# Softmax probabilities transposed in 128-key blocks, and two layer normalisations moved to ScalarE

**Trace summary.** One profiled execution on the slowest core, in us unless ns is written; L12 is line 12 of the kernel. 1 busy time (PEld: TensorE's weight loads), 2 busy tenths in 40 slices (PEclk: granted clock), 3 DMA queues, 4 the chain that ended last, 5 costly groups with the idle time before them and its releaser, 6 DMA issues.

```text
span 517.6 us, 8478 instructions
## 1 busy us (share of the span) xinstructions
PE 465.6 (90%) x2882; PEld 372.0 (72%) x2882; DVE 329.0 (64%) x719; ACT 182.6 (35%) x272; POOL 116.2 (22%) x179
## 2 busy tenths in 40 slices
PE   4898989999998999899999989998979895799981
PEld 3667768977986898689769878986877573355650
DVE  1965575296658847874866588468765541356783
ACT  2232255334434541553344345425522331122210
POOL 3114201040023011202400240113053002523234
PEclk9998999998999999999989999999998995599985
DMA  8801010001011010201010110000010010321100
GB/s 291 272 1 42 0 42 1 1 22 41 1 42 61 2 39 3 61 0 41 20 41 0 41 60 1 20 20 20 0 41 22 1 42 20 90 74 41 41 0 22
DMA packets 15769, 20.42 MB, mean 39 GB/s; under 512 B 2745, under 2 KB 11457, under 8 KB 15618
## 3 DMA queue, kind: packets, MB, share of 16 engines
q1 hardware_dynamic: 14592, 17.72, 10.3%
q0 software_dynamic: 576, 1.31, 1.0%
q10 hardware_dynamic: 578, 1.10, 0.7%
HBM read 13.57 MB, written 6.82 MB: 39 GB/s over the span
## 4 chain that ended last, share of the span: by engine, by line
PE 66%; issue 8%; ACT 6%; DVE 5%; POOL 2%; DMA 1%; DVEq 0%; ACTq 0%; POOLq 0%
PE psum_a L326 15%; PE psum_b L326 12%; PE psum_features L326 8%; PE psum_c L326 7%; PE psum_probs_t L487 5%; PE psum_scores L326 5%; PE psum_features L1480 3%; ACT phi L712 2%; PE psum_features L438 2%; ACT phi L715 2%; PE psum_scores L1480 2%; PE psum_a L1506 1%; PE psum_b L1506 1%; PE psum_b L454 1%; ACT x2T L693 1%
## 5 line engine op out<-in xcount | busy, mean ns | idle before, releaser
L326 PE MATMUL psum_b<-vcur,prT 77*128 77x96 f32 x512 | 66.4, 273 | 0.0
L326 PEld LDWEIGHTS psum_b<-vcur,prT 77*128 77x128 f32 x512 | 62.6, 192 | 2.7 <-ACT prT L693 2.3
L693 ACT ACTIVATE prT<-psum_probs_t 77x512 f32<-77x512 f32 x64 | 37.9, 593 | 64.7 <-PE psum_probs_t L487 64.2
L846 DVE TENSOR_REDUCE fmax<-psum_features 128x16 f32<-128x1024 f32 x32 | 39.1, 1221 | 6.9 <-PE psum_features L326 6.7
L326 PE MATMUL psum_features<-projbd,qk 64*128 64x256 f32 x256 | 36.3, 402 | 5.6 <-DVE phi L859 4.0
L487 PE MATMUL psum_probs_t<-cst,pr 128*77 128x128 f32 x256 | 39.8, 277 | 0.6 <-ACT pr L719 0.6
L859 DVE TENSOR_TENSOR phi<-psum_features,shift 128x1024 f32<-128x1024 f32 x32 | 39.2, 1224 | 1.1
L326 PEld LDWEIGHTS psum_a<-va,phi 128*128 128x128 f32 x256 | 31.6, 191 | 11.2 <-issue 10.6
L326 PE MATMUL psum_features<-xT,weights 128*128 128x256 f32 x128 | 33.1, 406 | 5.1 <-DMA xT<-in_xT 5.1
L326 PE MATMUL psum_a<-va,phi 128*128 128x96 f32 x256 | 34.8, 279 | 3.1 <-ACT phi L715 3.1
L712 ACT ACTIVATE phi<-phi 128x1024 f32<-128x1024 f32 x32 | 33.5, 1048 | 11.3 <-DVE phi L859 11.3
(11 more groups left out here) (212 smaller groups left out, 853.8 us busy)
## 6 DMA issues: line engine op xcount, KB each, us to landing
xT<-in_xT SPq DMA_DIRECT2D x8, 256.0 KB, 2.8
xrow<-in_x SPq DMA_DIRECT2D x8, 256.0 KB, 3.0
w<-in_w_units SPq DMA_DIRECT2D x8, 256.0 KB, 2.7
x_rows<-x SPq DMA_DIRECT2D x8, 256.0 KB, 2.1
y_rows<-y SPq DMA_DIRECT2D x8, 256.0 KB, 2.2
out<-x SPq DMA_DIRECT2D x8, 256.0 KB, 2.1
w_units<-in_w_units SPq DMA_DIRECT2D x1, 1024.0 KB
cst<-in_cst ACTq DMA_DIRECT2D x1, 845.0 KB, 6.5
```

The costliest lines, as they stand in the source:

```text
L326: return nc.tensor.matmul(o, l, r, start=start, stop=stop)
L693: return nc.scalar.activation(o, i, ACT.Copy, scale=s)
L846: nc.vector.tensor_reduce(fmax[:, u, :], PX[:].rearrange("p (h m) -> p h m", m=M), AX_X, ALU.max).then_inc(f_max, 1)
```

**Starting point.**

| | before |
|---|---|
| median of 3 executions | 514.86 us (514.75 to 516.48) |
| profiled execution, its own time | 519.4 us |
| its span in the profile | 517.6 us |
| TensorE matmul busy | 465.6 us, 90% of the span |
| TensorE weight load busy | 372.0 us, 72% |
| VectorE busy | 329.0 us, 64% |
| ScalarE busy | 182.6 us, 35% |
| GpSimd busy | 116.2 us, 22% |
| chain that ended last | TensorE 66%, "issue" 8%, ScalarE 6%, VectorE 5% |
| mean granted TensorE clock | 0.944 |

**Reference program.**

```
x1 = layernorm(x + favor_attention(x))                       # 16 heads, 64 features
q, k = rope(heads(x1 @ Wq.T + bq)), rope(heads(ctx @ Wk.T + bk))
attn = softmax(q @ k.T * 16 ** -0.5)                         # 16 heads, 256 x 77 each
x2 = layernorm(x1 + merge(attn @ heads(ctx @ Wv.T + bv)) @ Wo.T + bo)
out = layernorm(x2 + feed_forward(x2))                       # shared, and top-1 of 8 experts for 512 rows
```

**Change tried.** The eight heads' 77 probabilities of a unit (616 columns) are taken as five blocks of 128, the last one padded with zeros, so that a block can hold keys of two or three heads. A batch has 20 transposes in 5 groups, and 20 value products: the five of a unit accumulate on its 136 output columns, the first over all 136 and the others over 68 each. Their right-hand side `vbd` holds each head's values at the rows of its keys and zeros elsewhere. Its zeros and ones are loaded once at the start, and 12 small DMAs a batch put the values in. `prT` holds all 20 blocks. On ScalarE, `x1` and `x2` become one pass per 128 rows with the reciprocal root as a scale and a bias column, which GpSimd makes with two more operations.

```diff
+KC = 5
+HALF = DC * 4 * LK
+GROUPS = 2 * TT * KC // 4
+BLOCK_HEAD = (0, 1, 3, 4, 4)
+BLOCK_WIDE = (8 * DV,) + (4 * DV,) * (KC - 1)
...
+def value_pieces():
+    pieces = []
+    for h in range(8):
+        at = h * LK
+        while at < (h + 1) * LK:
+            i = at // P
+            n = min((h + 1) * LK, (i + 1) * P) - at
+            pieces.append((h, at % P, BLOCK_AT[i] + (h - BLOCK_HEAD[i]) * DV, at - h * LK, n))
+            at += n
+    return pieces
...
-        vcur = sb("vcur", [LK, PADDED])
+        vbd = sb("vbd", [P, DC, VALUES])
         smax = sb("smax", [P, 4, 8])
-        pr = sb("pr", [P, 4, 8 * LK])
-        prT = sb("prT", [LK, 2, 4, P])
+        pr = sb("pr", [P, 4, KC * P])
+        prT = sb("prT", [P, 4 * KC, P])
...
+            def place_values(b):
+                after(sp, av_mm, 4, b - 1, 4)
+                for h, row, at, key, n in PIECES:
+                    values = vx[key:key + n, b, :, h, :] if isinstance(b, int) else \
+                        vx[key:key + n, bass.ds(b, 1), :, h, :].rearrange("k b c e -> k (b c) e")
+                    sp.dma_start(vbd[row:row + n, :, at:at + DK], values).then_inc(vbd_in, 16)
...
             def step(a, b, c):
+                if b is not None:
+                    if isinstance(b, int) and b == 0:
+                        sp.wait_ge(L["vbd"], 16)
+                        sp.wait_ge(pre_act, 1)
+                    if isinstance(b, int) and b == 1:
+                        sp.wait_ge(pre_act, VALUE_EVENTS)
+                    place_values(b)
                 if a is not None and not (isinstance(a, int) and a == B - 1):
                     load_x(a + 1)
                 if c is not None:
+                    after(sp, x2_s, TT, c, TT)
+                    sp.dma_start(x2_dram.rearrange("(b t p) d -> b p t d", b=B, p=P)[c], x2[:]).then_inc(x2_stored, 16)
                     after(sp, y3_sum, TT, c, TT)
                     sp.dma_start(y3_dram.rearrange("(b t p) d -> b p t d", b=B, p=P)[c], y3[:]).then_inc(y3_stored, 16)
                     after(sp, x3_s, TT, c, TT)
                     sp.dma_start(out[c].rearrange("(t p) d -> p t d", p=P), x3[:]).then_inc(out_stored, 16)
-                if b is not None:
-                    after(sp, x2_s, TT, b, TT)
-                    sp.dma_start(x2_dram.rearrange("(b t p) d -> b p t d", b=B, p=P)[b], x2[:]).then_inc(x2_stored, 16)
...
-            def probs_T(b, u, s):
-                n = 2 * u + s
-                if s == 0:
-                    after(pe, s_exp, 4, b, u + 1)
-                if n == 0:
-                    after(pe, pt_out, 8, b - 1, 8)
+            def probs_T(b, g):
+                if g < 4:
+                    after(pe, s_exp, 4, b, g + 1)
+                if g == 0:
+                    after(pe, pt_out, GROUPS, b - 1, GROUPS)
                 else:
-                    after(pe, pt_out, 8, b, n)
+                    after(pe, pt_out, GROUPS, b, g)
                 for j in range(4):
-                    k = 4 * s + j
-                    last = nc.tensor.transpose(PT[0:LK, j * P:(j + 1) * P], pr[:, u, k * LK:(k + 1) * LK], ident)
+                    n = 4 * g + j
+                    last = nc.tensor.transpose(PT[:, j * P:(j + 1) * P], pr[:, n // KC, n % KC * P:(n % KC + 1) * P], ident)
                 last.then_inc(pt_mm, 1)
-            def weigh_values(b, u, s):
-                n = 2 * u + s
-                after(pe, pt_out, 8, b, n + 1)
-                if n == 0:
-                    after(pe, vcur_s, 1, b, 1)
+            def weigh_values(b, u):
+                c = u % 2
+                after(pe, pt_out, GROUPS, b, u + 2)
+                if u == 0:
+                    after(pe, vbd_in, 16 * len(PIECES), b, 16 * len(PIECES))
                     after(pe, qT_out, 1, b, 1)
-                if n == 4:
+                if u == 2:
                     after(pe, o_b, 2, b, 1)
-                for j in range(4):
-                    h = 8 * (u % 2) + 4 * s + j
-                    last = mm(PB[:, h * DV:h * DV + WIDE], prT[:, s, j, :], vcur[:, h * DV:h * DV + WIDE])
+                for i in range(KC):
+                    o = (8 * c + BLOCK_HEAD[i]) * DV
+                    last = mm(PB[:, o:o + BLOCK_WIDE[i]], prT[:, KC * u + i, :],
+                              vbd[:, c, BLOCK_AT[i]:BLOCK_AT[i] + BLOCK_WIDE[i]], i == 0, i == KC - 1)
                 last.then_inc(av_mm, 1)
...
                 if Bb:
-                    probs_T(b, 0, 0)
+                    probs_T(b, 0)
                     scores(b, 1)
                 if A and not first:
                     kv(a, 2)
-                if Bb:
-                    probs_T(b, 0, 1)
                 if A:
                     features(a, 3)
                 if first:
                     kv(a, 2)
-                if Bb:
-                    weigh_values(b, 0, 0)
                 if Cc:
                     after(pe, z_s, 1, c, 1)
                     after(pe, h_act, 2, c, 2)
...
                 if first:
                     pre_values(0)
                     pre_bias()
-                if Bb:
-                    weigh_values(b, 0, 1)
-                    probs_T(b, 1, 0)
-                    scores(b, 2)
                 if Bb and not A:
                     D_.prep_tensor(pe, 5)
                 if A:
                     kv(a, 3)
                 if Bb:
-                    probs_T(b, 1, 1)
-                    weigh_values(b, 1, 0)
+                    probs_T(b, 1)
+                    scores(b, 2)
+                    weigh_values(b, 0)
                 if A:
                     features_T(a, 0)
                 if Bb:
-                    weigh_values(b, 1, 1)
-                    probs_T(b, 2, 0)
-                if Bb:
+                    probs_T(b, 2)
                     scores(b, 3)
-                    probs_T(b, 2, 1)
-                    weigh_values(b, 2, 0)
+                    weigh_values(b, 1)
                 values_in_step_1(7)
                 if Cc:
                     after(pe, stz_s, TT, c, TT)
...
                 if Cc:
                     mm(PC[:, D:2 * D], z[:, P:2 * P], w3c_s[:]).then_inc(c_mm, 1)
                 if Bb:
-                    weigh_values(b, 2, 1)
-                    probs_T(b, 3, 0)
+                    probs_T(b, 3)
                 if Bb and not A:
                     D_.prep_tensor(pe, 6)
                 if A:
                     features_T(a, 1)
                 if Bb:
-                    probs_T(b, 3, 1)
-                    weigh_values(b, 3, 0)
+                    probs_T(b, 4)
+                    weigh_values(b, 2)
...
-                nc.scalar.activation(pr[:, u, :], pr[:, u, :], ACT.Exp, scale=SCALE).then_inc(s_exp, 1)
-            def pt(b, n):
-                s = n % 2
-                after(act, pt_mm, 8, b, n + 1)
-                if n >= 2:
-                    after(act, av_mm, 8, b, n - 1)
-                else:
-                    after(act, av_mm, 8, b - 1, 7 + n)
-                cp(prT[:, s].rearrange("k j t -> k (j t)"), PT[0:LK, :]).then_inc(pt_out, 1)
+                nc.scalar.activation(pr[:, u, 0:HALF], pr[:, u, 0:HALF], ACT.Exp, scale=SCALE).then_inc(s_exp, 1)
+            def pt(b, g):
+                after(act, pt_mm, GROUPS, b, g + 1)
+                after(act, av_mm, 4, b - 1, (4 * g + 3) // KC + 1)
+                cp(prT[:, 4 * g:4 * g + 4].rearrange("p n q -> p (n q)"), PT[:]).then_inc(pt_out, 1)
+            def normalize(b, y, nm, rs, rs_s, x, x_s):
+                after(act, rs_s, 4, b, 4)
+                for t in range(TT):
+                    nc.scalar.activation(x[:, t, :], y[:, t, :], ACT.Identity, scale=rs[:, t:t + 1], bias=nm[:, t:t + 1]).then_inc(x_s, 1)
...
+                    after(act, x1T_mm, 1, b - 1, 1)
+                    after(act, x1b_s, 1, b - 1, 1)
+                    normalize(b, y1, nm1, rs1, rs1_s, x1, x1_s)
                     after(act, xq_mm, 1, b - 1, 1)
                     out_of(b, x1T_mm, 1, 1, x1T[:].rearrange("p t c q -> p (t c q)"), PT[:], x1T_out)
+                if Cc:
+                    after(act, x2T_mm, 1, c - 1, 1)
+                    after(act, x2c_s, 1, c - 1, 1)
+                    after(act, x2_stored, 16, c - 1, 16)
+                    normalize(c, y2, nm2, rs2, rs2_s, x2, x2_s)
...
+                if A:
+                    f_exponent(a, 2)
                 if Bb:
                     pt(b, 0)
-                if A:
-                    f_exponent(a, 2)
-                if Bb:
-                    pt(b, 1)
                     s_exponent(b, 1)
-                if Bb:
-                    pt(b, 2)
                 if first:
                     pre_value(0)
+                if Bb:
+                    pt(b, 1)
                 if A:
                     f_exponent(a, 3)
                 if Bb:
-                    pt(b, 3)
                     s_exponent(b, 2)
                 if A:
                     ft(a, 0)
                 if Bb:
```

(105 more changed lines are left out.)

**Forecast.** TensorE was taken to set the pace mid-kernel. Six middle steps gaining about 1.7 us each and the first and last batch about 3 us made 16 us, less perhaps 1 us for the longer load: 499 us, range 484 to 511.

**After the run.** Slower: a run takes 1.2% more time than it did.

| | before | after |
|---|---|---|
| median of 4 executions | 515.67 us (514.75 to 519.30) | 522.79 us (521.92 to 522.83) |
| ratio, with its interval | | 1.0121 (1.0069 to 1.0173) |
| span of the profiled execution | 517.6 us | 521.0 us |
| TensorE matmul busy | 465.6 us | 447.6 us |
| mean granted TensorE clock | 0.944 | 0.926 |

The kernel became slower by 1.2%, and the interval leaves out 1. The profiled execution of before lay 4 us above its median, so the two traces differ by only 3.4 us.

A forecast was written before the change was run, and what follows sets the result against it.

The forecast's parts named there:

- The sum: Whole kernel: six middle steps gain about 1.7 us each, first and last batch about 3 us; 16 us in all.
- The block form saves about 3.8 us of TensorE work a batch: TensorE's value products and transposes: 10.5 us a batch falls to about 6.6 us, saving some 3.8 us, 30 us over eight.
- Width hardly matters for the products: TensorE records: 0.109 us at 96 columns, 0.110 us for a 128-column transpose; 136-column products only a little dearer.
- x2's passes delay the first key-value products of the linear attention by 1.4 us a step, and the third block of transposes waits 0.7 us: Six middle steps: ScalarE normalises x2 before copying va, charged 1.4 us a step; third transposes follow their scores, charged 0.7 us.
- the unlikely case: Six middle steps: granted TensorE clock sinks, say 0.98 to 0.90, costing 21 us, ending near 520 us; slower given 0.08.
- The strongest slower case: Narrower products and the extra wait sink TensorE's clock in six steps, costing 21 us, near 520 us; slower given 0.08.
- The first and the last batch gain 3 us each: First and last batch, outside the six middle steps: a gain of about 3 us each, within 16 us in all.

**Why the prediction was wrong.**

The forecast was 499 us, faster; measured were 522.79 us against 515.67, slower. **The main cause is the normalisation of x2 on ScalarE.** With that alone put back on VectorE the changed kernel took 504.82 us, 18 us less; with x1 alone put back it took 521.67 us; with both put back 502.91 us.

Where the time lies, in the profiled executions. A middle step is one that holds all three stages of the pipeline; there are six, with two steps ahead of them, two behind them, and the experts last. A slow stretch is a run of products on TensorE at the lower of its two clock levels. "Waits filled" is the changed kernel with ten products that nobody reads put into two waits of each middle step; it changes nothing elsewhere.

| us | before | after | block form alone | waits filled | x2 back on VectorE |
|---|---|---|---|---|---|
| start and first two steps | 95.15 | 95.70 | 91.70 | 94.37 | 95.57 |
| six middle steps | 286.06 | 285.04 | 269.39 | 275.95 | 271.56 |
| last two steps | 68.45 | 71.50 | 69.06 | 69.38 | 69.20 |
| experts | 67.94 | 68.76 | 69.35 | 69.10 | 67.87 |
| middle steps with a slow stretch | 2 | 5 | 0 | 0 | 2 |

The sum had the middle steps gain about 10 us and the other stretches 5. The middle steps gained 1.0 us and the others lost 4.4, so the forecast missed by about as much in the one as in the other.

- *The block form saves about 3.8 us of TensorE work a batch.* Right. TensorE's busy time in a middle step without a slow stretch fell from 45.8 to 42.1 us. With the block form alone and both normalisations on VectorE the kernel took 502.91 us against 516.48, so this part is a gain of 13.6 us.
- *Width hardly matters for the products.* Right as far as it was tested: with all value products 136 columns wide the kernel took 523.99 us, and such a step 46.12 us against 46.01.
- *x2's passes delay the first key-value products of the linear attention by 1.4 us a step, and the third block of transposes waits 0.7 us.* Right. The key-value products start 1.34 us later in their step, since the exponents that they need end as much later; the third transposes wait 0.89 us, and the first value products 0.23 us. Net, a middle step without a slow stretch gained 47.2 - 46.0 = 1.2 us, where 1.7 were forecast.
- *The clock was left to the unlikely case, and the sum has nothing for it.* This is the step that failed in the middle steps. In five of the six the granted clock fell right behind TensorE's waits of some 1.3 us each, ahead of the transposes of the cross attention's queries and ahead of the key-value products, at 1.5 us a step in four of them (46.0 us at a clock of 1.00, 47.5 at 0.96) and nearly 3 in one (48.9 at 0.93): about 9 us in all, against 3 us in two steps before. When the two waits were filled, the slow stretches vanished from the middle steps and the kernel took 511.57 us, though the exponents came no earlier. The strongest slower case had named narrower products and the extra wait together: the wait was right, but wider products brought nothing back. That its 520 us lie near the 522.79 is luck: it charged 21 us to the clock in these steps, and 499 and 21 already make 520, with nothing left for the gain that it said waits would eat.
- *The first and the last batch gain 3 us each.* This step failed too. With the block form alone the first two steps did gain 3.4 us, but the last two and the experts gained nothing (69.06 and 69.35 us against 68.45 and 67.94). In the last two steps TensorE is busy only 52.9 of 68.45 us before, and 3.6 us of work taken off it there did not shorten them. In the changed kernel the first two steps lost their gain and the last two took 71.50 us. With the waits filled the instructions of these stretches are the same, yet they took 3.1 us less, mostly at a higher granted clock (0.87 for 0.82 in the last two steps, 1.00 for 0.96 in the second). So part of this loss is the clock as well; why it fell there stays open.

So the sum mixed a true saving with a price that was charged only at the length of the wait. The wait's price was its length plus a slow stretch behind it. For x2 alone the traces tell the two apart: of the 16.8 us that its return to VectorE took off, 13.5 are in the middle steps, 7.3 of them because a step without a slow stretch takes 44.8 us and not 46.0, and 6.2 because fewer steps have one.

The two parts also do not add. The normalisation alone, on the kernel before, cost 12 us by the ratio and 15 by the medians (531.25 against 516.48), with slow stretches in two of the middle steps, as before. The ratios of the two parts, 0.9713 and 1.0235, multiply to 0.994, and both together gave 1.012; with the block form, which leaves TensorE more idle in a step without a slow stretch (3.9 us of 46.0, against 2.6 of 48.5 with the normalisation alone), the slow stretches became the rule. Why the clock needs both is not settled. The counts are of one execution each, and they do not follow the length of the waits alone: with waits of 0.85 and 0.51 us there were two slow steps before and none with the block form alone. The runs show that filling the waits is enough to keep the clock up there, not how much idle time is too much.

**What to carry to other kernels.**

Before work is moved to an engine that looks idle on average, read the stretch in which it would land: ScalarE was busy 35% of the span, but x2 landed just ahead of a chain of passes for which TensorE already waited. On a kernel that keeps TensorE nearly full, price a new wait at its length plus the slow stretch that can follow it. Do not credit work taken off TensorE in steps where it waits for other engines. And test the two halves of a change apart: here one was worth 13.6 us, and the other cost 12 to 15 us.

**What was unexpected of the hardware.**

- Adding work made the kernel faster. Ten products a step that nobody reads took the changed kernel from 522.79 to 511.57 us; TensorE's granted clock then stayed at 1.00 in all six middle steps, those with all three stages, which accounts for 9 us of it by the traces. The feed-forward's eight records took 1.99 us there and up to 3.78 us in a slow stretch of the kernel whose value products were all 136 columns wide, a ratio of 1.9, close to that of the clock's two levels, 2.4 and 1.2 GHz.
- VectorE's sum of two arrays in SBUF (of the rotated queries, `qr`), 0.69 us alone, took 1.45 us when started at 353.67 us beside a GpSimd addition that ran from 353.30 to 354.57 us: it ended at 355.12 us, 0.55 us after that addition. In the six middle steps of every profiled kernel it took 1.43 to 1.63 us where x2 was on ScalarE, and 0.69 us where x2 was on VectorE. Freed of x1 and x2, VectorE came to the sum 0.24 us earlier in its step and ended it 0.52 us later. The Trainium skill, "SBUF — State Buffer", section "SBUF: two separate sides", says that a VectorE operation with two SBUF inputs and a GpSimd operation that reads SBUF share a pair of ports that one of them holds to its end; this trace agrees, with the 0.55 us, a little less than the 0.69 us alone. It cost the step nothing here, as the key-value products right behind waited for ScalarE's exponents in any case.
